# Attention and feed-forward steps placed among the expert pairs, over three sets of PSUM banks

### Which function is being tuned?

```python
x = x + tanh(g_xattn[0]) * L0_xattn(layernorm(x), ctx)    # A: top 2 of 8 experts, 128 -> 512 -> 128, relu
x = x + tanh(g_ffn[0])   * L0_ffn(layernorm(x))           # B: top 8 of 32 experts (4 of 8 groups)
                                                          #    silu(x Wg) * (x Wu) * combine, then Wdown, + shared
x = x + tanh(g_xattn[1]) * L1_xattn(layernorm(x), ctx)    # C: Q K V, softmax(Q K^T / sqrt(8)) V, Wo
x = x + tanh(g_ffn[1])   * L1_ffn(layernorm(x))           # D: gelu(x W1 + b1) W2 + b2, W ternary, 128 -> 512 -> 128
```

### What was edited?

The loops over bodies are unrolled by the program instead of running as a loop on the chip. What stood behind the pairs is spread over the slots of the pairs of the same or the next body; only the scores of three of the four sequence groups, four exponentials and some of the transposes and weighted sums stay behind the pairs. D's hidden layer stands at pairs 8 and 9, its gelu at pair 8. The banks are dealt out anew: gate and up rotate over three banks, the spread weights have one, three banks `M` serve the small steps, and the scores of the four groups go to three sets of two banks, each group's probabilities being transposed into the set its scores came from. `down` now takes the activations as the stationary operand, so its result has tokens on partitions and `b_copy` and `b_out_T` fall away. `combine`, `ctx_lo`, `query_lo` and the key's low part go from VectorE to GpSimd; `rank8` is replaced by `max` and `match_replace`; the four key masks cover both halves in one operation each.

```diff
-        SLOTS = dict(ctx=4, norm_C=1, T_C=6, q=8, k=10, norm_D=7, T_D=13, norm_B=16,
-                     weigh=13)
+        S = dict(scores0=15, probs_T3=0, weighted2=0, weighted3=1, heads_norm2=0, heads_norm3=1,
+                 norm_C=0, rstd_C=0, normalise_C=1, T_C=2, C_hi=2, C_lo=2, q_pe=3, q_act=3, q_lo=3,
+                 ctx_hi=1, ctx_lo=1, k_pe=4, k_act=4, k_lo=4, masks=6, v_pe=5, v_dve=5,
+                 o_T=1, o_hi=1, o_lo=1, project=2, c_update=3, norm_D=3, rstd_D=4, normalise_D=5, T_D=6, D_hi=6, D_lo=6,
+                 hidden=(8, 8, 8, 9), gelu=8, gelu_hi=9, gelu_lo=10, d_out=12, d_update=13,
+                 weigh=2, combine=5, norm_B=7, rstd_B=8, normalise_B=9, T_B=11, B_hi=11, B_lo=11, route=12, score=12,
+                 groups=12, mask=13, top=14, comb_T=15, comb_hi=15, comb_lo=15, gather=6)
+        GU, SPREAD = (ps4[:, 2, :], ps4[:, 0, :], ps4[:, 3, :]), ps4[:, 1, :]
+        SC = (ps2, ps4[:, 0:2, :], ps4[:, 2:4, :], ps2)
+        M = (ps_misc[:, :], ps2[:, 0, :], ps2[:, 1, :])
+        BANK = dict(o_T=0, project=1, T_C=2, q=0, k=1, v=2, T_D=0, h0=0, h1=1, h2=2, h3=0, T_B=1, route=2, d_out=0,
+                    comb_T=0)
...
# ScalarE, in the body (before: the gelus and their f16 copies straight from PSUM, behind the pairs)
+                        if e == S["gelu"]:
+                            for k in range(FC):
+                                gelu(D, k)
+                        if e == S["gelu_hi"]:
+                            gelu_hi(D, 0)
+                            gelu_hi(D, 1)
...
# TensorE
             def gate_up(c, e):
...
-                at_least(pe, b_u_used, NP * c + max(e - 1, 0))
-                split_mm(ps4[:, e % 2, :], wpart(wgu_g, e), x).then_inc(b_g_ready, 1)
-                split_mm(ps4[:, 2 + e % 2, :], wpart(wgu_u, e), x)
+                    at_least(pe, b_u_used, n - 1)
+                split_mm(g_bank(n), wpart(wgu_g, e), x).then_inc(b_g_ready, 1)
+                at_least(pe, b_silu_ready, n)
+                split_mm(u_bank(n), wpart(wgu_u, e), x).then_inc(b_up_ready, 1)
             def spread(c, e):
...
-                at_least(pe, b_act_ready, NP * c + max(e - 1, 0))
+                at_least(pe, b_act_ready, NP * c + e)
...
             def down(c, e):
...
-                split_mm(ps_out[:, :], wpart(wdn, e), (b_ah[:, e % (LAG + 1), :], b_al[:, e % (LAG + 1), :]),
-                         start=(e == 0), stop=(e == NP - 1)).then_inc(b_down_done, 1)
+                for j in range(JT):
+                    t = slice(j * P, (j + 1) * P)
+                    last = split_mm(ps_out[:, t], (b_ah[:, n % (LAG + 1), t], b_al[:, n % (LAG + 1), t]),
+                                    wpart(wdn, e), start=(e == 0 and j == 0), stop=(e == NP - 1), shared=True)
+                last.then_inc(b_down_done, 1)
...
# TensorE, behind the pairs of a body (scores of group 0 stand at pair 15)
+                for p in range(3):
+                    if has(C) and p > 0:
+                        scores(C, p, 0)
+                    if has(B):
+                        down(B, NP - LAG + p)
+                    if has(C) and p > 0:
+                        scores(C, p, 1)
                 if has(C):
...
+                    probs_T(C, 0)
+                    scores(C, 3, 0)
+                    weighted(C, 0)
+                    scores(C, 3, 1)
+                    probs_T(C, 1)
+                    weighted(C, 1)
+                    probs_T(C, 2)
...
# VectorE, behind the pairs
                 if has(C):
                     shift(C, 0)
-                    values(C)
                     shift(C, 1)
                 if has(B):
                     b_update(B)
                 if has(C):
                     shift(C, 2)
...
                     heads_norm(C, 0)
                     shift(C, 3)
...
                     heads_norm(C, 1)
```

More of the change, by code:

```diff
@@ L175, in build_flamingo @@
         dve_chain = sem("dve_chain")
-        nB, nC, nD = (Norm(n, sb, sem) for n in ("B", "C", "D"))
+        nB, nC, nD = (Norm(n, sb, sem, depth) for n, depth in (("B", 2), ("C", 1), ("D", 1)))
         cx = {}
@@ L475, in is_first, with g_bank, u_bank, head_pair @@
+        def g_bank(n):
+            return GU[2 * (n % NP) % 3]
+        def u_bank(n):
+            return GU[(2 * (n % NP) + 1) % 3]
+        def head_pair(n):
+            bank, half, pair = n // 4, n % 4 // 2, n % 2
+            return 2 * (2 * half + bank) + pair
         def is_first(k):
@@ L557, in _ @@
             load_ctx("C", 1)
-            with sp.Fori(2, NC) as i:
+            for i in range(2, NC):
                 load_ctx("C", i)
@@ L701, in _ @@
                     gather(0, k, j)
+            combine(0)
             rstd(nB, 0)
@@ L705, in _ @@
                     gather(1, k, j)
-            def body(i):
-                S = slots(i)
+            for i in range(NC + 2):
+                B, C, D = i, i - 1, i - 2
                 for e in range(NP):
[L710 to L726, removed]
+                    if has(C):
+                        if e == S["rstd_C"]:
+                            rstd(nC, C)
+                        if e == S["ctx_lo"]:
+                            ctx_lo("C", C)
+                        if e == S["q_lo"]:
+                            query_lo(C)
+                        if e == S["k_lo"]:
+                            key_lo(C)
+                    if has(D):
+                        if e == S["rstd_D"]:
+                            rstd(nD, D)
+                        if S["gelu_lo"] <= e < S["gelu_lo"] + 2:
+                            gelu_lo(D, 2 * (e - S["gelu_lo"]))
+                            gelu_lo(D, 2 * (e - S["gelu_lo"]) + 1)
+                    if has(B + 1):
+                        if e == S["combine"]:
+                            combine(B + 1)
+                        if e == S["rstd_B"]:
+                            rstd(nB, B + 1)
+                    if has(B + 2) and S["gather"] <= e < S["gather"] + TOP * JT:
+                        g = e - S["gather"]
+                        gather(B + 2, g % TOP, g // TOP)
+                    if has(B):
+                        low_part(B, e)
         @block.scalar
@@ L912, in _ @@
             score(0)
-            def body(i):
+            silu(0, 0)
+            comb_hi(0)
+            for i in range(NC + 2):
                 B, C, D = i, i - 1, i - 2
-                S = slots(i)
-                if late_weights(i):
-                    comb_hi(B)
                 for e in range(NP):
                     if has(B):
-                        silu(B, e)
+                        if (B, e) != (0, 0):
+                            silu(B, e)
                         if e >= 1:
@@ new lines, in _ @@
+                        if e == S["gelu_hi"]:
+                            gelu_hi(D, 0)
+                            gelu_hi(D, 1)
+                    if has(B + 1):
+                        if S["weigh"] <= e < S["weigh"] + TOP:
+                            weigh(B + 1, e - S["weigh"])
+                        if e == S["normalise_B"]:
+                            normalise(nB, B + 1)
+                        if e == S["B_hi"]:
+                            norm_hi(nB, B + 1)
+                        if e == S["score"]:
+                            score(B + 1)
+                        if e == S["comb_hi"]:
+                            comb_hi(B + 1)
@@ L976, in body @@
-                if has(C):
-                    o_hi(C)
-            run_pipeline(act, body)
         @block.vector
@@ L1472, in _ @@
             route_top(0)
-            def body(i):
+            comb_lo(0)
+            for i in range(NC + 2):
                 B, C, D = i, i - 1, i - 2
-                S = slots(i)
                 chain.restart()
-                if late_weights(i):
-                    comb_lo(B)
                 for e in range(NP):
-                    if e == S["norm_C"] and has(C):
-                        dve.wait_ge(b_x_done, C + 1)
-                    if e == S["norm_D"] and has(D):
-                        dve.wait_ge(c_x_done, D + 1)
-                    if is_first(i) and e == EARLY["norm"]:
-                        dve.wait_ge(a_x_done, 2)
-                    if has(B + 1) and not is_first(i) and e == S["norm_B"]:
-                        dve.wait_ge(a_x_done, B + 2)
@@ L1489, in body @@
                     if has(B):
                         pair(B, e)
-                    if is_first(i) and e == EARLY["combine"]:
-                        combine(1)
-                    if is_first(i) and e == EARLY["norm"]:
-                        norm(nB, 1)
-                    if has(B + 1) and not is_first(i):
-                        if e == S["norm_B"] - 1:
-                            combine(B + 1)
-                        if e == S["norm_B"]:
-                            norm(nB, B + 1)
+                    if has(D):
+                        for p in (2, 3):
+                            if e == S["heads_norm%d" % p]:
```

(163 more changed lines are left out.)

524 lines of the change are left out of this document (207 added, 317 removed).

### What does the profiler show before the change?

How to read it: one execution, slowest core, us unless ns; L and a number is a source line. 1 busy time by engine, 2 the same in 40 slices (tenths; PEclk the granted TensorE clock), 3 DMA queues, 4 the chain that set the end, 5 groups by cost and what they waited for, 6 DMA issues and landing times.

```text
span 940.0 us, 18846 instructions
## 1 busy us (share of the span) xinstructions
PE 739.0 (79%) x6268; PEld 447.5 (48%) x6268; DVE 655.7 (70%) x1385; ACT 511.4 (54%) x936; POOL 418.5 (45%) x411
## 2 busy tenths in 40 slices
PE   5049898980696998997897898799789979986493
PEld 5037777770232336435543643553374355454371
DVE  3985788661665787688689688858968886773622
ACT  2736766651452554565565655646655656744442
POOL 5548776614451750472383166138315613522012
PEclk9999999996697897898899899879969978997567
DMA  8413543441000000000010010001001000000000
GB/s 304 147 51 89 169 132 78 72 58 42 21 1 0 27 9 2 18 17 2 12 34 3 2 36 9 0 11 33 0 0 33 11 0 11 13 1 12 2 1 23
DMA packets 32066, 34.89 MB, mean 37 GB/s; under 512 B 5152, under 2 KB 26144, under 8 KB 31232
## 3 DMA queue, kind: packets, MB, share of 16 engines
q1 hardware_dynamic: 27456, 24.71, 8.5%
q0 software_dynamic: 4544, 9.32, 4.8%
HBM read 24.70 MB, written 9.31 MB: 36 GB/s over the span
## 4 chain that ended last, share of the span: by engine, by line
PE 34%; issue 23%; DVE 22%; POOL 10%; ACT 6%; DMA 3%; ACTq 1%; SPq 0%; DVEq 0%; POOLq 0%; another core or an unknown queue 0%
PE ps L1556 6%; PE ps L1557 5%; PE ps L1558 5%; POOL b_al L632 4%; PE ps L1706 3%; PE ps_out L1556 2%; POOL stage L691 2%; POOL w L697 2%; DVE stage L1237 2%; DVE b_su L1376 2%; ACT a_r L815 2%; PE ps_out L1788 2%; PE ps_out L1557 2%; PE ps_out L1558 2%; ACT stage L834 2%
## 5 line engine op out<-in xcount | busy, mean ns | idle before, releaser
L632 POOL TENSOR_TENSOR b_al<-b_act,b_ah 128x512 f16<-128x512 f32 x136 | 159.3, 1172 | 201.8 <-ACT b_ah L861 186.9
L1376 DVE TENSOR_TENSOR b_su<-ps,b_silu 128x512 f32<-128x512 f32 x136 | 93.5, 688 | 57.3 <-PE ps L1706 28.4
L855 ACT ACTIVATE b_silu<-ps 128x512 f32<-128x512 f32 x136 | 80.0, 590 | 82.9 <-PE ps L1558 75.0
L861 ACT ACTIVATE b_ah<-b_act 128x512 f16<-128x512 f32 x136 | 85.0, 625 | 66.2 <-DVE b_act L1379 66.2
L668 POOL DMA_INDIRECT a_rows<-x_rows,slot_token x78 | 94.5, 1212 | 46.9 <-issue 18.2
L697 POOL TENSOR_TENSOR w<-w 128x512 f16<-128x512 f32 x32 | 36.8, 1154 | 175.8 <-ACT w L905 175.8
L1379 DVE TENSOR_TENSOR b_act<-ps,b_su 128x512 f32<-128x512 f32 x136 | 94.0, 692 | 5.5 <-POOL b_al L632 0.8
L691 POOL DMA_INDIRECT stage<-y_slots,idx_now x64 | 66.3, 1036 | 13.5 <-issue 9.8
L815 ACT ACTIVATE a_r<-ps,b1T 128x256 f32<-128x256 f32 x156 | 61.3, 476 | 19.4 <-PE ps L1558 15.2
L1788 PEld LDWEIGHTS ps_out<-cbuf,w 128*64 128x64 f32 x1024 | 65.4, 157 | 11.3 <-issue 6.8
L1788 PE MATMUL ps_out<-cbuf,w 128*64 128x18 f32 x1024 | 68.7, 226 | 0.0
(11 more groups left out here) (310 smaller groups left out, 1984.8 us busy)
## 6 DMA issues: line engine op xcount, KB each, us to landing
y_slots<-a_y SPq DMA_DIRECT2D x39, 128.0 KB
stage<-a_w SPq DMA_DIRECT2D x2, 1024.0 KB, 11.2
x_rows<-a_rows SPq DMA_DIRECT2D x8, 256.0 KB, 2.2
cxC_f<-ctxT SPq DMA_DIRECT2D x8, 256.0 KB, 2.9
out<-a_r SPq DMA_DIRECT2D x8, 256.0 KB, 2.2
a_rows<-x_rows,slot_token POOLq DMA_INDIRECT x78
a_r<-ctxT SPq DMA_DIRECT2D x1, 1024.0 KB, 6.2
cbuf<-ctxT SPq DMA_DIRECT2D x1, 1024.0 KB, 10.5
```

The lines of the kernel that those rows point to most:

```text
L632: pool.tensor_tensor(b_al[:, e % (LAG + 1), :], b_act[:, e % 2, :], b_ah[:, e % (LAG + 1), :], ALU.subtract).then_inc(b_al_ready, 1)
L855: act.activation(b_silu[:, e % 2, :], ps4[:, e % 2, :], ACT.Silu, scale=1.0 / WSCALE)\
L861: act.activation(b_ah[:, e % (LAG + 1), :], b_act[:, e % 2, :], ACT.Copy).then_inc(b_ah_ready, 1)
L1376: TT(b_su[:, e % 2, :], ps4[:, 2 + e % 2, :], b_silu[:, e % 2, :], ALU.mult).then_inc(b_u_used, 1)
```

### How fast was the old version?

| what | before |
|---|---|
| median of three runs (lowest, highest) | 941.37 us (940.7, 944.86) |
| profiled execution, its own time | 942.14 us |
| its span in the trace | 940.0 us |
| mean granted clock of TensorE | 0.886 |
| busy: TensorE matmul / VectorE / ScalarE / GpSimd | 739.0 / 655.7 / 511.4 / 418.5 us |
| the chain that ended last: TensorE / issue / VectorE / GpSimd / ScalarE | 34% / 23% / 22% / 10% / 6% |

### What was predicted before the run?

Pairs were taken as bound by TensorE, VectorE close behind, the rest as a hand-over chain. Bodies of about 67 instead of 78.0 us save some 80 us over seven and a half, the tail about 8: 853 us, range 815 to 900.

### Did it help?

Run time went up by 8.3%.

The changed kernel takes 1019.91 us (median of four runs, 1018.56 to 1020.3) against 941.04 us before in the same runs: the ratio is 1.083, 95% interval 1.080 to 1.086, so it is 79 us slower. The profiled execution took 1019.52 us, its span is 1017.8 us.

A forecast was written before the change was run, and what follows sets the result against it.

The forecast's parts named there:

- The work and the part behind the pairs: Per body, TensorE has some 61 us of work at full clock; about 13 us, mainly four shifts, stay behind the pairs.
- VectorE was to lose 6 us per chunk: In each body, VectorE gives about 6 us of work to GpSimd and to fewer masks.
- puts the rest into the pairs: Remaining steps from behind the pairs go into them; TensorE and VectorE there both grow to about 50 us.
- three table loads: On ScalarE, three more activation table loads per body, 1.28 us each, as a price of the change.
- the stalls that it named: In the pairs, lumps of VectorE work stall the next pair, as fewer banks leave less slack; no size given.
- the steps behind the pairs: In the old body, 30 us behind the pairs are a chain of hand-overs, with TensorE's 25.2 us at clock 0.73.
- the tight bank rotation: Every pair waits for VectorE's extra work: pairs of 3.9 us, bodies of 80 us, about 955 us; slower 0.09.
- The tail: The tail, with 27 us at 11 us of TensorE work, should lose about 8 us.

### Why was the prediction wrong?

**The main cause.** The feed-forward of layer D now runs its chain through ScalarE and GpSimd in the middle of the pairs, and TensorE stops for it there. With its gelu, f16 copies and low parts left out and its matmuls kept, the changed kernel's ratio to the kernel before falls from 1.083 to 1.001: about 72 us by the medians, 77 by the ratios. Over the seven steps from the first to the last B update, TensorE's idle time falls with that from 90 to 66 us, because its waits for a silu (12.3 us) and at D's second layer (12.7 us) are gone, and the busy time lost at the lower clock falls from some 77 to 53 us (estimate: busy time times what the granted clock lacks to 1). With the matmuls gone too the kernel takes 927.8 us, and the kernel before without its feed-forward 924.5 us. So the place of the feed-forward explains nearly all of the 79 us, and without it the rest of the change neither gains nor loses by a measurable amount. The engines' own work on the chain was left out together with the hand-overs (ScalarE's busy time over the seven steps fell from 323 to 283 us), so the two were not told apart.

**The work and the part behind the pairs: right in size.** The forecast put TensorE's work at 61 us per chunk at full clock and the part left behind the pairs at about 13 us. Busy time times granted clock gives 61 us before and 63 after, and the part is 13.0 us. One reading was off: it took 30 us of the old body for the part behind the pairs, but cut at the last up matmul that part was 36.6 us, and the pairs were 41.4 us and not 48. VectorE was to lose 6 us per chunk and lost (424.5 - 376.4) / 7 = 6.9.

**The step that failed: "puts the rest into the pairs", as work that only adds to the engines there.** It made pairs of some 54 us, reckoned at full clock, and bodies of 67 us; the pairs take 73.4 us and the bodies 86.4. None of the engines is full in that time: TensorE is busy 62.8 us, VectorE 44.8, ScalarE 40.9, GpSimd 39.7. The granted clock in these pairs is 0.85, so some 9 us of TensorE's 62.8 are lost to it (estimate: 62.8 x 0.15), and 10.6 us are idle; together that is about what the pairs ran over. Beside the work the forecast priced only three table loads; the stalls that it named, behind lumps of VectorE work, got no number, and the waits on D's chain were not in it. What moved with the work is its hand-overs. In one chunk TensorE's next up matmul waits 2.04 us for a silu that stands behind the gelu in ScalarE's queue, and later 2.41 us at D's second layer, which GpSimd has not finished preparing; half-clock matmuls follow. Against the kernel before, idle time over the seven steps rose by 21 us and the loss at the lower clock by 25 us (33 when added up stretch by stretch).

**The unspoken half of that step.** The forecast took the steps behind the pairs for cost that could be removed. The feed-forward there was almost free: without it the old kernel's time from one B update to the next falls from 78.0 to 77.2 us. TensorE's work over seven chunks fell by some 18 us (by busy time and granted clock), and most of that came back as idle time (69 to 73 us) and as time lost at the lower clock (52 to 61 us). So taking it from that place could free little. The attention steps that moved gave no measurable time back either: without the feed-forward the changed kernel takes 927.8 us and the kernel before 924.5, with overlapping intervals.

**The table loads.** Three more per body were forecast, one more came in each body that holds a gelu among pairs: 29 loads against 22. With the gelu replaced by silu, which takes both loads out of the pairs, the kernel gains 6.6 us. The Trainium skill, in "ScalarE: Activation LUTs", Rules for kernel authors, advises to finish all work of one table set before switching; the trace shows what a switch and the way back cost here, two loads of 1.283 us around four gelus. It is still the smaller part. The larger lies in the rest of the chain through ScalarE and GpSimd, and its price can't be read from single waits: with D's second layer two pairs later and the transposes of the routing weights one pair later, 24.9 us of waits over the seven steps went, but the idle time fell from 90 to 87 us and the kernel gained 6.2 us; one wait of 4.69 us stood elsewhere. How the 72 us divide among the gelu, the copies and the low parts was not tried.

**The way it was to end slower.** The forecast named the tight bank rotation, with bodies of 80 us and 955 us. The old kernel with just these waits takes 962.6 us, 20 us more, so the rotation does cost time by itself; but a second spread bank in the changed kernel gains nothing (1019.5 us), and the changed kernel without the gelu chain keeps the rotation at 78.4 us per chunk. The rotation may be what leaves the pairs too little slack for the hand-overs; that was not tested.

**The tail.** 8 us less were forecast, 15 us more came. The slots also order the two bodies without pairs: the scores of the last chunk stand behind the whole feed-forward of the chunk before; D's second layer waits 6.4 us for GpSimd there and again in the last body. Leaving out the feed-forward takes 26.8 us off this tail and 10.2 us off the old one, in the profiled runs.

### What carries over to other kernels?

Work that stands among waits may already be free: leave it out where it is and see what the time does, before paying to move it. When steps are moved between others in the engines' queues, cost the hand-overs too, and not only the busy time: look for the last instruction on each engine that the next step of the dense stream stands behind, and ask whether the buffers leave slack for it. Removing one wait from such a stretch may only move it, as it did here; leaving out a whole chain shows its price.

### What did the runs show of the hardware?

VectorE's operations on small SBUF tiles stretched beside GpSimd tensor operations: 1.57 and 1.89 us instead of 0.23 us, ending within 0.1 us of the GpSimd operation's end. That is how the rows stand in time; no run tested it apart. The Trainium skill, in "GPSIMD Engine Reference", Specifications, says that GpSimd's SBUF interfaces are shared with VectorE, with contention when the VectorE instruction has two SBUF inputs or runs in a 2-port performance mode. The trace agrees for the operation of 1.89 us, which reads two SBUF inputs; which mode that of 1.57 us ran in, no row shows.

A group's busy sum can double at the same pace. The down matmuls before (three of 512 columns) and after (twelve of 128), one of three groups each:

```profile
L1556 PE MATMUL ps_out<-b_ah,wdn 128*128 128x512 f16 x136 | 53.3, 392 | 3.3 <-POOL b_al L632 3.2
```

```profile
L1527 PE MATMUL ps_out<-wdn,b_ah 128*128 128x128 f16 x544 | 104.7, 229 | 0.9 <-POOL b_al L636 0.8
```

The sum went from 53.3 to 104.7 us, but undisturbed pairs start 2.36 us apart before (576.49 and 578.85 us) and 2.39 us after (676.87 and 679.26 us), since neighbouring matmuls overlap. The Trainium skill, in "Trainium Kernel Development and Optimization", Performance Expectations, warns that matmul busy time is a bad metric for how close a kernel is to roofline, because matmuls are pipelined; these two sums agree.
